# Attention in 64 halves of 512 queries, with the row sums split between GpSimd and a ones matmul

### Which function is being tuned?

```python
q = split_heads(layernorm(x) @ Wq.T); k = split_heads(ctx @ Wk.T); v = split_heads(ctx @ Wv.T)
scores = einsum('bhqd,bhkd->bhqk', q, k) / sqrt(32);  scores = where(mask, scores, -inf)
x = x + merge_heads(softmax(scores) @ v) @ Wo.T
y = layernorm(x); y_prev = y shifted by one token
xr = mu_r * y + (1 - mu_r) * y_prev;  xk = mu_k * y + (1 - mu_k) * y_prev
out = x + sigmoid(xr @ W_r) * (square(relu(xk @ W_k)) @ W_v)
```

### What was edited?

`attend` goes through 64 halves of a group, each with all 1024 keys and 512 queries. Per half there are 32 units of one score matmul and one exponential, with three score banks; the maxima tiles are 128 queries x 512 keys in four single banks, two partial maxima being joined by one small operation, and their making runs up to 20 tiles further ahead, so that the turn falls at unit 17 of the half before. All eight probability chunks have their own buffer. Gathers are 512 queries wide and come in four batches of two chunks. GpSimd adds chunks 0 to 4; chunks 5, 6 and 7 and GpSimd's sum are the four parts of the ones matmul, which uses a place in the ring of score banks. VectorE adds no probabilities. ScalarE copies the sums and the output; the division moves to `finish`, where GpSimd does it on the loaded attention output ahead of its split.

```diff
-        M0, M1, TURN = 2, 27, 28
-        PARTS = 4
-        RING = 4
-        ADDED = 6
+        NH = NB * NG
+        COLS = HG * TT
+        TILES = COLS * NB
+        RING = 3
+        MRING = 4
+        AHEAD = 20
+        TURN = TILES - AHEAD + 5
+        PER = U // 4
+        GATHER_AT = 4
+        SUM_STEP = 2
+        BEFORE_SUMS = SUM_STEP * PER + GATHER_AT
+        ADDED = 5
...
-        prob = [sb(f"prob{k}", [P, HG, L]) for k in range(RING)]
-        acc = [sb(f"acc{p}", [P, HG, L]) for p in range(2)]
+        prob = [sb(f"prob{k}", [P, HG, BLK]) for k in range(KC)]
+        acc = [sb(f"acc{p}", [P, HG, BLK]) for p in range(2)]
...
-        m_bank = [ctx.enter_context(nc.psum_tensor(f"b_m{k}", [P, L], F32)) for k in range(2)]
-        score = [ctx.enter_context(nc.psum_tensor(f"b_score{k}", [P, BLK], F32)) for k in range(2)]
-        out_bank = ctx.enter_context(nc.psum_tensor("b_out", [P, L], F32))
+        m_bank = [ctx.enter_context(nc.psum_tensor(f"b_m{k}", [P, BLK], F32)) for k in range(MRING)]
+        score = [ctx.enter_context(nc.psum_tensor(f"b_score{k}", [P, BLK], F32)) for k in range(RING)]
+        out_bank = ctx.enter_context(nc.psum_tensor("b_out", [P, BLK], F32))
...
+            def unit(i, r, u):
+                n, p = i * 4 + r, r // 2
                 h, kc = u % HG, u // HG
+                if u == 0:
+                    pe.wait_ge(max_set, n * 32 + 32)
+                if not (early(n, 1) and u < RING):
+                    pe.wait_ge(read_out, place(n, u) - (RING - 1))
+                nc.tensor.matmul(place_bank(n, u)[:], k_stack[p][:, h, kc * P:(kc + 1) * P],
+                                 q_stack[p][:, r % 2, h, :], start=True, stop=True).then_inc(scored, 1)
+
+            def gather(i, r, step):
...
+                pe.wait_ge(read_out, place(n, (step + 1) * PER - 1) + 1)
+                for kc in range(2 * step, 2 * step + 2):
+                    for h in range(HG):
+                        last = nc.tensor.matmul(out_bank[h * DH:(h + 1) * DH, :], v_in[p][:, kc, h * DH:(h + 1) * DH],
+                                                prob[kc][:, h, :], tile_position=(0, h * DH),
+                                                start=kc == 0, stop=kc == KC - 1)
                 last.then_inc(gathered, 1)
...
+            def make_sums(n, odd):
+                pe.wait_ge(pool_added, (n + 1) * A)
+                pe.wait_ge(read_out, sums_place(n) - (RING - 1))
+                parts = [acc[odd]] + prob[ADDED:]
+                for k, part in enumerate(parts):
+                    for h in range(HG):
+                        last = nc.tensor.matmul(sums_bank(n)[h * DH:(h + 1) * DH, :], ones_block[:], part[:, h, :],
+                                                start=k == 0, stop=k == len(parts) - 1, tile_position=(0, h * DH))
+                last.then_inc(scored, 1)
...
                 for u in range(U):
+                    unit(i, r, u)
+                    for e in ((u,) if u < TURN else (u, u + 1) if u == TURN else (u + 1,)):
+                        if e < len(plan):
+                            fill(i, r, m_of(r, e), plan[e], used(n, e) - (MRING - 1))
+                    step, at = u // PER, u % PER
+                    if at == GATHER_AT - 1:
+                        if step > 0:
+                            gather(i, r, step - 1)
+                        elif not early(n, 1):
+                            gather(i - 1 if r == 0 else i, (r + 3) % 4, 3)
+                        if step == SUM_STEP and not early(n, 1):
+                            make_sums(n - 1, (r + 1) % 2)
...
+            def divide(n):
+                pool.wait_ge(a_loaded, n * 16 + 16)
+                pool.wait_ge(inverse_loaded, n * (16 * HG) + 16 * HG)
+                nc.gpsimd.tensor_tensor(a_in[:], a_in[:], a_half[1][:].bitcast(F32), ALU.mult).then_inc(a_divided, 1)
...
+            divide(0)
+            with pool.Fori(0, NB * B - 1) as n:
+                low_and_power(n)
+                divide(n + 1)
+            low_and_power(NB * B - 1)
```

More of the change, by code:

```diff
@@ L400, in attend @@
         ones_block = sb("ones_block", [P, DH])
[L401 removed]
+        sums = sb("sums", [P, BLK])
         sums_in = sb("sums_in", [P, W])
         inverse = sb("inverse", [P, W])
[L404 to L408 removed]
@@ L431, in attend @@
         block = ctx.enter_context(nc.Block())
[L433 to L477, removed]
@@ L479, in attend, with early, place, place_bank @@
-        LOADS = 7
+        def early(n, least):
+            return isinstance(n, int) and n < least
+        def place(n, u):
+            return u if early(n, 1) else n * PLACES + (u - 1 + (u >= BEFORE_SUMS))
+        def place_bank(n, u):
+            return score[(u if early(n, 1) else u - 1 + (u >= BEFORE_SUMS)) % RING]
+        def sums_place(n):
+            return (n + 1) * PLACES + (-1 if isinstance(n, int) and n == NH - 1 else BEFORE_SUMS - 1)
+        def sums_bank(n):
+            return score[(-1 if isinstance(n, int) and n == NH - 1 else BEFORE_SUMS - 1) % RING]
@@ new lines, in attend, with entries @@
+        START = [("tile", 0, k) for k in range(TILES)] + [("turn", 0, 0)] + [("tile", 1, k) for k in range(AHEAD)]
+        def entries(n):
+            if isinstance(n, int) and n == NH - 1:
+                return []
+            rest = [("tile", 1, k) for k in range(AHEAD, TILES)]
+            if isinstance(n, int) and n == NH - 2:
+                return rest + [("turn", 1, 0)]
+            found = rest + [("tile", 2, k) for k in range(AHEAD)]
+            return found[:TURN] + [("turn", 1, 0)] + found[TURN:]
@@ L481, in _, with used, m_of, halves @@
+        def used(n, e):
+            return n * ENTRIES + (len(START) + e)
+        def m_of(r, e):
+            return m_bank[(len(START) + r * ENTRIES + e) % MRING]
+        def halves(eng, half):
+            for r in range(4):
+                half(0, r)
+            with eng.Fori(1, NH // 4 - 1) as i:
+                for r in range(4):
+                    half(i, r)
+            for r in range(4):
+                half(NH // 4 - 1, r)
         @block.sync
@@ L484, in load_head @@
                 done = head_loaded[p][h]
[L485 to L488, removed]
+                for row, s in enumerate((0, 0, 1)):
+                    sp.dma_start(q_stack[p][row * DH:(row + 1) * DH, :, h, :].bitcast(F32),
+                                 q_half[s][g, h * DH:(h + 1) * DH, :].rearrange("d (j t) -> d j t", j=NB)
+                                 ).then_inc(done, 16)
+                for row, s in enumerate((0, 1, 0)):
+                    sp.dma_start(k_stack[p][row * DH:(row + 1) * DH, h, :].bitcast(F32),
+                                 k_half[s][g, h * DH:(h + 1) * DH, :]).then_inc(done, 16)
                 sp.dma_start(k_stack[p][STACK - 1:STACK, h, :].bitcast(F32), mask_rows[g].rearrange("(a k) -> a k", a=1)
@@ L501, in spread_inverse, with store_raw, move_sums @@
-            def spread_inverse(g, plan):
-                sp.wait_ge(m_free, read(g + 1, plan, "sums"))
+                    sp.dma_start(q_stack[p][STACK + s:STACK + s + 1, j, :, :].bitcast(F32),
+                                 max_half[s][:].bitcast(F32)).then_inc(max_set, 16)
+            def store_raw(n, g, r):
+                sp.wait_ge(raw_made, n + 1)
+                j = r % 2
+                sp.dma_start(attended[g, :, j * BLK:(j + 1) * BLK], raw[j][:]).then_inc(stored[j], 16)
+            def move_sums(n):
+                sp.wait_ge(read_out, sums_place(n) + 1)
+                if not early(n, 1):
+                    sp.wait_ge(inverse_made, n)
@@ L514, in store, with store_inverse @@
[L514 to L530, removed]
+            def store_inverse(n):
+                sp.wait_ge(inverse_made, n + 1)
+                sp.dma_start(inverse_rows[n].rearrange("h (a w) -> (h a) w", w=W), inverse[:]).then_inc(inverse_stored, 16)
@@ new lines, in half @@
+            def half(i, r):
+                n = i * 4 + r
+                if r % 2 == 0 and not early(n, 2) and not (isinstance(n, int) and n == NH - 2):
+                    g, p = i * 2 + (r // 2 + 1), 1 - r // 2
+                    for h in range(HG):
+                        sp.wait_ge(scored, place(n - 1, U - HG + h) + 1)
+                        load_head(g, p, h)
+                    sp.wait_ge(gathered, n * 4)
+                    load_v(g, p)
+                if not early(n, 1):
+                    store_raw(n - 1, i * 2 + (r - 1) // 2, r + 3)
+                if not early(n, 2):
+                    store_inverse(n - 2)
+                if ("turn", 1, 0) in entries(n):
+                    set_maxima(r + 1, used(n, entries(n).index(("turn", 1, 0))) + 1)
+                if not early(n, 1):
+                    move_sums(n - 1)
@@ L532, in _ @@
             sp.wait_ge(ones_made, 1)
             for p in range(2):
-                for stack, first, rows in ((q_stack, STACK - 1, 1), (k_stack, STACK, 2)):
```

(229 more changed lines are left out.)

126 lines of the change are left out of this document (37 added, 89 removed).

### What did one profiled run look like?

How to read it: one execution, slowest core, us unless ns; L and a number is a source line. 1 busy time by engine, 2 the same in 40 slices (tenths; PEclk the granted TensorE clock), 3 DMA queues, 4 the chain that set the end, 5 groups by cost and what they waited for, 6 DMA issues and landing times. The chain is left out here.

```text
span 3560.2 us, 60311 instructions
## 1 busy us (share of the span) xinstructions
PE 3338.0 (94%) x19600; PEld 2040.1 (57%) x19600; DVE 2386.3 (67%) x2800; ACT 1625.5 (46%) x2827; POOL 1616.2 (45%) x698
## 2 busy tenths in 40 slices
PE   7999999799999999999999999999996699999999
PEld 5888887344444444444444444444442588888887
DVE  4444453676767767767677776676675577777775
ACT  2222222165655655555555555565564233433332
POOL 0000000286867867767677686686785111111010
PEclk8999999699999999999999999999998799999999
DMA  5555564413222232232322322323221222111221
GB/s 190 205 198 200 200 211 152 110 52 100 61 80 79 61 103 62 71 87 62 90 68 61 103 61 73 85 61 90 69 61 46 68 71 71 58 54 64 71 71 47
DMA packets 181213, 331.89 MB, mean 93 GB/s; under 512 B 31836, under 2 KB 66692, under 8 KB 181028
## 3 DMA queue, kind: packets, MB, share of 16 engines
q1 hardware_dynamic: 181032, 329.06, 30.0%
HBM read 209.20 MB, written 118.10 MB: 92 GB/s over the span
## 5 line engine op out<-in xcount | busy, mean ns | idle before, releaser
L685 ACT ACTIVATE b_prob<-b_score 128x512 f32<-128x512 f32 x2048 | 1143.7, 596 | 864.6 <-PE b_score L557 840.8
L713 DVE TENSOR_REDUCE b_neg_max<-b_m 128x1 f32<-128x1024 f32 x1024 | 1233.1, 1223 | 388.3 <-PE b_m L586 377.2
L655 POOL TENSOR_TENSOR b_acc<-b_acc,b_prob 128x1024 f32<-128x1024 f32 x512 | 1200.5, 2406 | 0.0
L557 PE MATMUL b_score<-b_q_stack,b_k_stack 99*128 99x512 f32 x2048 | 788.8, 441 | 77.4 <-issue 54.0
L586 PE MATMUL b_m<-b_k_stack,b_q_stack 97*128 97x512 f32 x2048 | 730.8, 440 | 34.2 <-DMA b_k_stack<-mask_rows 31.1
L568 PE MATMUL b_out<-b_prob,b_v_in 128*32 128x256 f32 x8192 | 668.2, 402 | 0.1
L557 PEld LDWEIGHTS b_score<-b_q_stack,b_k_stack 99*128 99x128 f32 x2048 | 395.4, 195 | 410.4 <-ACT b_prob L685 181.8
L655 POOL TENSOR_TENSOR b_acc<-b_prob 128x1024 f32<-128x1024 f32 x128 | 302.3, 2375 | 597.7 <-ACT b_prob L685 597.6
L586 PEld LDWEIGHTS b_m<-b_k_stack,b_q_stack 97*128 97x128 f32 x2048 | 353.0, 196 | 321.0 <-issue 236.4
L568 PEld LDWEIGHTS b_out<-b_prob,b_v_in 128*32 128x32 f32 x8192 | 166.9, 109 | 352.9 <-issue 247.0
L271 POOL TENSOR_TENSOR a_rstd<-a_variance,a_power 128x4 f32<-128x4 f32 x16 | 16.2, 1012 | 520.4 <-DVE a_variance L321 520.4
(11 more groups left out here) (86 smaller groups left out, 2712.7 us busy)
## 6 DMA issues: line engine op xcount, KB each, us to landing
b_q_stack<-q_half SPq DMA_DIRECT2D x384, 128.0 KB
b_k_stack<-k_half SPq DMA_DIRECT2D x384, 128.0 KB
q_half<-a_q_out SPq DMA_DIRECT2D x32, 1024.0 KB, 5.8
k_half<-a_k_out SPq DMA_DIRECT2D x32, 1024.0 KB, 5.4
a_x_in<-in_x_dram SPq DMA_DIRECT2D x16, 1024.0 KB, 7.9
a_c_in<-in_ctx_dram SPq DMA_DIRECT2D x16, 1024.0 KB, 5.8
v_rows<-a_v_out SPq DMA_DIRECT2D x64, 256.0 KB, 2.9
b_v_in<-v_rows SPq DMA_DIRECT2D x32, 512.0 KB, 4.3
```

The lines of the kernel that those rows point to most:

```text
L557: nc.tensor.matmul(score[half][:], k_stack[p][:, h, kc * P:(kc + 1) * P], q_stack[p][:, h, half * BLK:(half + 1) * BLK], start=True, stop= ...
L655: nc.gpsimd.tensor_tensor(acc[p][:, h, :], prob[0][:, h, :] if kc == 1 else acc[p][:, h, :], prob[kc % RING][:, h, :], ALU.add).then_inc(p ...
L685: nc.scalar.activation(prob[kc % RING][:, h, half * BLK:(half + 1) * BLK], score[half][:], ACT.Exp).then_inc(exp_made, 1)
L713: nc.vector.tensor_reduce(neg_max[:, k:k + 1], bank[:], mybir.AxisListType.X, ALU.max, negate=True).then_inc(m_free, 1)
```

### How fast was the old version?

| | |
|---|---|
| median of three runs | 3567.82 us (3561.59 to 3572.74) |
| profiled execution, span | 3560.2 us |
| TensorE (PE) busy | 3338.0 us, 94% |
| VectorE (DVE) busy | 2386.3 us, 67% |
| ScalarE (ACT) busy | 1625.5 us, 46% |
| GpSimd (POOL) busy | 1616.2 us, 45% |
| TensorE weight loads (PEld) busy | 2040.1 us, 57% |

### What did the forecast say?

TensorE was taken to set the attention stage's pace: 66.9 us a group falling to about 61.6, 170 us less in all, with perhaps 10 us added in the last stage and about 5 lost at attention's end; 3400 us, range 3310 to 3500.

### Did it help?

Change in run time: +15.9%.

| | before | after |
|---|---|---|
| median | 3567.77 us (3561.59 to 3572.74, 4 runs) | 4136.33 us (4130.55 to 4137.53, 4 runs) |
| profiled span | 3560.2 us | 4133.5 us |
| TensorE busy | 3338.0 us, 94% | 3335.7 us, 81% |
| VectorE busy | 2386.3 us, 67% | 2819.1 us, 68% |
| ScalarE busy | 1625.5 us, 46% | 1577.0 us, 38% |

The ratio is 1.1589, with a 95% interval of 1.1572 to 1.1605: 568 us slower. The forecast was 3400 us.

A forecast was written before the change was run, and what follows sets the result against it.

The forecast's parts named there:

- 32 take 22 us a half against TensorE's 30, so it waits in bursts but does not bind: VectorE's attention reductions, about 0.7 us each for 512 elements: 32 take 22 us a half against TensorE's 30, not binding.
- TensorE gathers idle time and the clock falls more often: Attention stage, the slower case: short banks and gather-plus-sums bursts idle TensorE; 69 us a group, kernel 3640 us; slower given 0.11.
- Wider gathers pay for the extra row sums: Attention's TensorE matmuls: 16 gathers 14.1 us plus eight ones steps 7.0 us; in all 53.7 us a group against 54.3 before.
- the other 12.6 us: Attention group time beyond matmuls before: pauses, low clock, maxima waits, singly issued matmuls; 4 to 5 us expected to go.
- The turn at unit 17 has its transfer hidden: Attention stage: the turn of the maxima, at unit 17 of 32, should have its transfer hidden; no separate size given.
- Perhaps 10 us at the start of the last stage: Last stage: a division on GpSimd, mostly behind matmuls, costs perhaps 10 us at the stage's start.

### Why was the prediction wrong?

**The main cause.** The change adds one VectorE operation per half that reads two SBUF tiles, the minimum that joins the two partial maxima, and GpSimd, which reads SBUF too, is at that moment in a run of additions. In 62 of the 64 halves VectorE's operation did not end until the run was over: it took a median of 10.98 us instead of 0.17 us. It holds up VectorE's reductions and the transpose of the maxima, so TensorE stands still for about 10 us in every half. With the same minimum formed by a reduction of one tile, and nothing else changed, the kernel took 3322.2 us instead of 4136.3 us, against 3560.5 us for the kernel before measured beside it. With the operation unchanged and GpSimd held back until it was done, it took 3320.1 us. So the rest of the change gains 238 us, and this one operation costs about 814 us.

**"32 take 22 us a half against TensorE's 30, so it waits in bursts but does not bind", said of VectorE's reductions: the step that failed.** The operation that joins the two partial maxima, though named in the change, has no term in this sum; it was put at nothing without a reason. The reductions themselves were forecast at about 0.7 us and measure 0.68 us, so 21.8 us, and that was right. With 16 columns the joining looks too small to count. But its length was set by its wait for GpSimd and not by its columns: 10.98 us in the median. VectorE takes its work in order, so it stopped the reductions that free the maxima banks, and TensorE, which needs the joined maxima for its transpose, stopped as well: VectorE did bind, in one place. And the trace of the kernel before had the warning. There VectorE's division of the output, also an operation with two SBUF inputs, normally took 1226 to 1554 ns (minimum and median), and once, in the last group, this (timeline of the kernel before, VectorE and GpSimd):

```profile
2695.53 32.75 DVE L740 TENSOR_TENSOR b_result<-b_raw,b_inverse_wide 128x1024 f32<-128x1024 f32 x1 [5.76 <-DMA b_inverse_wide<-inverse_rows]
...
2689.87 37.33 POOL L655 TENSOR_TENSOR b_acc<-b_acc,b_prob 128x1024 f32<-128x1024 f32 x16
```

It began in the middle of a run of sixteen additions that ended at 2727.20 us, and ended 1.08 us after it, about its own length. Of the other 31 divisions 30 began within the last 0.6 us of a run, and one met none; VectorE's additions of probabilities (1210 to 1227 ns, 128 times) all fell where GpSimd stood still. The last stage had the same sign: 14 of its 64 final additions (two SBUF inputs) took 5.1 us instead of 0.68 us, each beside one GpSimd subtraction of 4.9 us:

```profile
L1084 DVE TENSOR_TENSOR o_nat<-o_nat,c_x x64: 677/681/5110, 2866.5 to 3554.7; 128x512 f32<-128x512 f32 x64
```

In the attention stage of the kernel before the two engines meet almost only at the edges of GpSimd's runs; the change put its operation in the middle of one. The prediction read only the mean of the groups that it summed.

The Trainium skill, page "SBUF — State Buffer", section "Who interferes with whom", says that a VectorE instruction with two SBUF inputs contends with a GpSimd instruction that reads SBUF, while one with at most one SBUF input, outside the modes that use both port pairs, does not. This case agrees on both: in the kernel with the one-input form, 0.18 us for the reduction within a run of twelve additions, and 0.27 us, in the same run, for the subtraction of the maxima halves, whose one input is in PSUM. The same page of the Trainium skill, section "Summary: rules for kernel authors", says that the second to issue is blocked until the first finishes. The additions of the last stage agree (5.1 us beside one subtraction of 4.9 us). In the attention stage the operation waited for more than that: nine additions, one every 1.23 us, ended one after another while it stood. The measurement decides: count with the whole run.

It was not so every time. In the last half the same operation began inside a run of sixteen additions (the first four in a row of their own) and ended with the addition that was then in flight (VectorE, then GpSimd, changed kernel):

```profile
3251.49 0.62 DVE L726 TENSOR_TENSOR b_neg_max<-b_neg_part 128x16 f32<-128x16 f32 x1
...
3247.07 5.01 POOL L657 TENSOR_TENSOR b_acc<-b_prob 128x512 f32<-128x512 f32 x4 [18.11 <-ACT b_prob L698]
3252.03 14.87 POOL L657 TENSOR_TENSOR b_acc<-b_acc,b_prob 128x512 f32<-128x512 f32 x12
```

GpSimd went on with twelve more additions without a pause. Why the operation passed here and in 62 other halves did not is open; no run tells it.

**"TensorE gathers idle time and the clock falls more often": named only as the other side, at 3640 us.** The direction was right, the reason given (short maxima banks, and a gather and the row sums in one burst) was not. With the ones matmul cut to one part of four the kernel still took 3943.6 us, and TensorE's idle time a half stayed at 10.9 us (11.0 us with all four). And with banks, gathers and row sums as they were, but the joining as a reduction, it was 0.7 us. The mean granted clock from 1000 to 2000 us was 0.84, against 0.96 in the kernel before and 0.98 with the one-input form, as TensorE went on at 1.2 GHz for part of the time after each pause. From the one-input form to the changed kernel a half grows from 28.4 to 41.1 us: 10.3 us more idle time of TensorE, and 2.4 us in which it is busy longer with the same matmuls.

**"Wider gathers pay for the extra row sums", 53.7 us of matmuls a group; of the other 12.6 us 4 to 5 go, which makes 61.6 us: the first right, the second too cautious.** With the joining as a reduction of one tile a group takes 56.8 us. Its matmuls were sized about right: between two turns of that kernel (1510.12 to 1537.60 us) a batch of gathers took 1.75 to 1.86 us, the four parts of the row sums 3.54 us and the 64 score and maxima matmuls 16.5 us, which makes 54.7 us a group. So 2.1 us of other time are left, where 7.9 us were forecast. Of the 12.6 us that the forecast began with, 2.7 us were never there: 66.9 us a group came from the whole stage divided by 32, with its opening, while the turns of the maxima follow each other every 64.2 us. Of the rest, TensorE's idle time fell from 3.1 to 1.4 us a group, and its busy time from 61.0 to 55.4 us. So the change saved 7.4 us a group where 5.3 us were forecast, and the kernel without the stuck operation lies 78 us under the forecast of 3400 us, inside its range.

**"The turn at unit 17 has its transfer hidden": right.** In the kernel before, the first score matmul of a group waited for this transfer 15 times between 1000 and 2000 us, 9.0 us in all; with the joining as a reduction of one tile no such wait is among the waits of that stretch.

**"Perhaps 10 us at the start of the last stage": right.** The first matmul of the output projection waited 25.4 us instead of 14.9 us, as the division on GpSimd (4.5 us) and its inputs come first. From there to the end it takes 782.8 us instead of 780.7 us.

### What carries over to other kernels?

Before adding a VectorE operation, count its SBUF inputs and look at what GpSimd does at that moment: with two inputs during a run of GpSimd operations that read SBUF, price it at what is left of the run, not at its own length. Use a form with one SBUF input (here a reduction over both parts), or make GpSimd wait for it; each of the two recovered the whole loss here. An operation with its other input in PSUM was not held up either (0.27 us). In a trace, look at the maximum of a group beside its mean, and search for tiny instructions with durations of microseconds.

### What did the runs show of the hardware that was not expected?

- VectorE's held-up operation was, but for the last half or group, not let through between GpSimd's instructions. It ended within 0.04 us of the end of GpSimd's run in 62 of 64 halves of the changed kernel, and in 31 of 32 groups of the kernel before with a small operation added. In the last half it ended with the addition in flight, after 0.62 us; in the first GpSimd had not begun. 
- In the changed kernel the loop closes on itself: GpSimd's run ends because the held-up operation has stopped TensorE and with it the supply of probabilities. How long the operation takes is set by GpSimd's backlog at that moment, 10.98 us in the median for additions of 1.28 us, and 9.84 us for additions of 2.38 us.
- What a pause costs in clock differed much between two kernels with pauses of similar length. After a pause of 10.25 us the changed kernel had a mean clock of 0.79 over the next 9.6 us and then full speed. After 8.4 us the kernel before with the small operation stayed at 1.2 GHz for 40 us, with TensorE busy for 38.6 of them. It was not the same after each of its pauses: in the next group it was low from about 1625 to 1642 us only. Why is open; no run here tells it.
